# Second pass of an adaptive-norm block: output projection and second norm's transposes one step later

## The chip, the cores and the metric

The kernel runs on one core of a Trainium2 chip. The metric is device microseconds (us) of one execution, the median of several runs. The engines of the core are TensorE (PE in the profile; PEld is its weight load), VectorE (DVE), ScalarE (ACT), GpSimd (POOL) and SyncE (SP, which here only issues DMAs).

## The reference, cut to what matters

```python
# x: (16, 512, 256), 16 blocks of 512 tokens
h = layernorm(x) * (1 + ca) + sa
x = x + ga * causal_attention(h)              # first pass of the kernel
h = layernorm(x) * (1 + cb) + sb              # everything from here on is the second pass
r = rmsnorm(h) * gamma1
q = r @ Wq + bq;  k, v = split(((r @ Wdown + bdown) @ Wup + bup))
att = softmax(q k / 4)                        # for each token, over its 16 heads
h = h + (att v) @ Wo + bo                     # the output projection
r2 = rmsnorm(h) * gamma2                      # the second norm
gate = softmax(r2 @ Wg + bg)
h = h + sum over 8 experts of gate[e] * (r2 @ We[e])
x = x + gb * h
```

Products that must be exact to float32 are made of a high and a low part of each operand (three matmuls in place of one).

## The kernel before, in words

Two passes follow each other. The first does the causal attention, the second all that stands below the comment in the reference. Only the second pass is touched. It works on one block of 512 tokens at a time as a pipeline of five stages over the blocks: in round b the engines do the layernorm of block b+2 (norm), the first products of block b+1 (first), the attention over heads of block b (attention), the output projection and second norm of block b-1 (output), and the experts of block b-2 (experts). `five_stages` (line 733) runs rounds -2 to 17, so at both ends some stages are absent.

A round is cut into 16 steps, `s` from 0 to 15. There is no planner: each engine has a function `a_round` that walks the steps and issues what the engine does in each, in the order written there, and semaphores (`x.wait_ge`) order the engines among each other. So an instruction that waits holds up all behind it on its engine. A table at the head of the file and tests such as `if s == 11` in each engine's functions say at which step a piece stands.

One step of TensorE from 9 to 15 holds, in this order: weighted values of the attention of the step before (`weighted_values`, line 1349), transposed scores (`scores_t`, 1335), one unit of six expert matmuls (`experts_part`, 1447), and last the output stage's piece if the step has one (`output_step`). Steps 0 to 8 have scores (`scores`, 1319) and, from 2 to 7, the first products in their place. The matmuls of `split_products` all carry line 91.

The output stage of block b-1 in a round, before the change:

- POOL multiplies the attention outputs by the inverse sums in steps 8 and 9 (line 1276), which gives `o_t` (in the profile a part of `shared`).
- ACT copies the high parts `o_hi` in step 10 (line 1176); POOL takes the low parts `o_lo` in its step 10 (line 1283).
- PE projects in step 11: 24 matmuls with `wo_hi`, `wo_lo` (line 91), after waits for both parts.
- DVE adds the result to `x2` in step 11 (line 992) and then takes the mean squares (line 944).
- POOL takes the inverse root in its step 12 (line 1240), ACT scales the rows into `hn` in step 13 (line 1115), behind its expert unit of that step (line 1206).
- PE transposes `hn` in step 13 (line 1414).
- ACT takes the high part of the first pair of token tiles in step `H2_AT` = 14 (`h2_high`, line 1185), DVE the low part in the same step (`h2_low`, line 932). The second pair follows in step 0 of the next round, on both engines.
- In step 0 of the next round PE needs the first pair for its first expert unit, and the second pair for the gate logits (`gates`, matmuls with `wg_hi`, line 91).

Beside these, in the last steps DVE does: the copies out of the attention (`keep_outputs`, line 1073) in steps 10, 12, 14 and, at its end, 15; the expert sums (line 1042) in even steps; the layernorm of block b+2 in step 13 (lines 952, 99 to 107, 955, 957), its end in step 14 (line 963) and the mean squares of it in step 15 (line 944); and the first maxima of the next block's scores (line 1050) in step 0. POOL does sums of scaled expert results (line 1248), inverse roots (1240) and, from step 12 to 15, one token tile of the final result in each step (lines 1253, 1257, 1259). ACT does the exponentials (1166), scaled expert results in odd steps (1206), and copies of the next queries and keys (`relay`, 1159) in steps 12, 13 and 14.

The weighted values of step 15 wait for the copy out of the attention in DVE's step 14:

```python
def weighted_values(b, i):          # step 15 has i == 6
    if i % 2 == 0:
        pe.wait_ge(o_kept.sem, o_kept.at(b, i // 2))
```

SP's DMAs of a round are in an order of their own, with waits for semaphores; none stands at a step.

Of the kernel before, what the change touches and what calls it, by code (L numbers as in the profile page):

```python
# [59 lines left out]
VALUES_AT = (3, 4, 5, 6)  # L60
INVERSE_AT = (7, 7, 7, 8, 8, 8, 9, 9)
KEEP_AT = (10, 12, 14, 15)
H2_AT = 14
ADDED_AT = [[], [0]] + [[s] if s % 2 == 0 else [] for s in range(2, ROUND)]
SCALED_AT = [[], [], [1]] + [[s] if s % 2 else [] for s in range(3, ROUND)]
SUMS_AT = [[] for _ in range(ROUND)]
# [20 lines left out]
def split_products(pe, dst, hi, lo, w_hi, w_lo, tiles):  # L87

    steps = [s for t in range(tiles) for s in ((hi(t), w_hi(t)), (hi(t), w_lo(t)), (lo(t), w_hi(t)))]
    for n, (stationary, moving) in enumerate(steps):  # L90
        last = pe.matmul(dst, stationary, moving, start=n == 0, stop=n == len(steps) - 1)  # L91
    return last
# [647 lines left out]
def pass_two(nc, ctx, ps, ident, minus_half, x1_d, mod_d, xf_d, gamma1, wq, bq, wdown, bdown, wup, bup, wo, bo, gamma2,  # L740
# [110 lines left out]
    with nc.Block() as block:  # L851
# [77 lines left out]
        def _(dve):  # L929
# [7 lines left out]
            def mean_squares(b, k, src):  # L937

                for j in range(NT):
                    if k == 1:  # L940
                        dve.wait_ge(xf_done.sem, xf_done.at(b, j + 1))
                    else:
                        dve.wait_ge(x2_done.sem, x2_done.at(b, j // 2 + 1))
                    dve.tensor_tensor_reduce(hn[:, j, :], src[:, j, :], src[:, j, :], 1.0 / D, RMS_EPS, ALU.mult,  # L944
                                             ALU.add, ms[k][:, j:j + 1]).then_inc(ms_done[k].sem, 1)
# [38 lines left out]
                                 k_lo)  # L984

            def output_step(b, s):
                if s == 11:

                    dve.wait_ge(x2_loaded.sem, x2_loaded.at(b, 16))
                    for h in range(2):  # L990
                        dve.wait_ge(wo_done.sem, wo_done.at(b, h + 1))
                        dve.tensor_tensor(x2[:, 2 * h:2 * h + 2, :],
                                          ps[:, A_BANK + WO_AT[h], :].rearrange("p (j d) -> p j d", j=2),
                                          x2[:, 2 * h:2 * h + 2, :], ALU.add).then_inc(x2_done.sem, 1)
                    mean_squares(b, 2, x2)
# [7 lines left out]
            def h2_low(b, h):  # L1003
                dve.wait_ge(h2t_hi.sem, h2t_hi.at(b, h + 1))
                tok = slice(h * D, (h + 1) * D)
                low_part(h2_p[1][:, :, tok], halves(A_BANK + H2T_AT[h]), None, h2_p[0][:, :, tok], h2t_lo)
# [70 lines left out]
            def a_round(b, norm, first, attention, output, experts):  # L1077
                for s in range(ROUND):
                    if attention:
                        for i in SCORES_AT[s]:  # L1080
                            maxima(b, i)
                            if i % 4 == 3:
                                maxima_by_row(b, i // 4)
                        if s in VALUES_AT:
                            values(b, VALUES_AT.index(s))
                        for c in [c for c, at in enumerate(KEEP_AT) if at == s and c < 3]:
                            keep_outputs(b, c, output)
                    if experts and s == 0:
                        h2_low(b - 2, 1)
                    if output and s == H2_AT:  # L1090
                        h2_low(b - 1, 0)
                    if experts:
                        gates_step(b - 2, s)
                    for n in ADDED_AT[s] if experts else ():
                        experts_unit(b - 2, n)
                    if first:
                        first_step(b + 1, s)
                    if norm:
                        norm_step(b + 2, s)
                    if output:  # L1100
                        for n in [n for n, at in enumerate(INVERSE_AT) if at == s]:
                            inverse_sums(b - 1, n)
                        output_step(b - 1, s)
                    if attention and s == KEEP_AT[3]:
                        keep_outputs(b, 3, output)
# [4 lines left out]
        def _(act):  # L1110
            def scaled_rows(b, k, src, done):

                act.wait_ge(rstd_done[k].sem, rstd_done[k].at(b, 1))
                for j in range(NT):
                    act.activation(hn[:, j, :], src[:, j, :], ACT.Copy, scale=rstd[k][:, j:j + 1]) \  # L1115
                        .then_inc(done.sem, 1)
# [44 lines left out]
            def probabilities(b, i):  # L1161
                for u in range(2):
                    act.wait_ge(score_t_done.sem, score_t_done.at(b, 2 * i + u + 1))
                    if u == 0:
                        act.wait_ge(pv_done.sem, pv_done.at(b, i))
                    act.activation(probs[:, u, :], ps[:, S_BANK + u, :], ACT.Exp, scale=SCALE) \  # L1166
                        .then_inc(exp_done.sem, 1)

            def output_step(b, s, first):
                if s == 10:  # L1170
                    if first:
                        act.wait_ge(v_done.sem, v_done.at(b + 2, 4))
                    for t in range(ND):
                        act.wait_ge(o_norm.sem, o_norm.at(b, t + 1))

                        act.activation(o_p[0][:, t, :].rearrange("p (m j k) -> p j m k", j=4, k=TG),
                                       o_t[:, t, :].rearrange("p (j m k) -> p j m k", j=4, k=TG), ACT.Copy) \
                            .then_inc(o_hi.sem, 1)
                if s == 13:
                    scaled_rows(b, 2, x2, h2_done)  # L1180

            def h2_high(b, h):
                act.wait_ge(h2t_done.sem, h2t_done.at(b, h + 1))
                act.wait_ge(moe_done.sem, moe_done.at(b - 1, CH + 4 * (h + 1)))
                act.activation(h2_p[0][:, :, h * D:(h + 1) * D], halves(A_BANK + H2T_AT[h]), ACT.Copy) \
                    .then_inc(h2t_hi.sem, 1)
# [23 lines left out]
            def a_round(b, norm, first, attention, output, experts):  # L1210
                for s in range(ROUND):
# [9 lines left out]
                    if attention and s >= TRANSPOSED_FROM:  # L1221
                        probabilities(b, s - TRANSPOSED_FROM)
                    if output and s == H2_AT:
                        h2_high(b - 1, 0)
# [70 lines left out]
        def _(pe):  # L1295
# [96 lines left out]
                        up_product(ps[:, A_BANK + V_AT[x], :], ND + x).then_inc(v_done.sem, 1)  # L1392

            def output_step(b, s, first, attention):
                if s == 11:
                    pe.wait_ge(o_hi.sem, o_hi.at(b, ND))
                    pe.wait_ge(o_lo.sem, o_lo.at(b, ND))
                    pe.wait_ge(lg_done.sem, lg_done.at(b - 1, 1))
                    if first:
                        pe.wait_ge(v_kept.sem, v_kept.at(b + 2, 4))  # L1400
                    for j in range(NT):
                        tok, h = slice(j * P, (j + 1) * P), j // 2
                        last = split_products(pe, ps[:, A_BANK + WO_AT[h], j % 2 * D:(j % 2 + 1) * D],
                                              lambda t: o_p[0][:, t, tok], lambda t: o_p[1][:, t, tok],
                                              lambda t: wo_p[0][:, t, :], lambda t: wo_p[1][:, t, :], ND)
                        if j % 2:
                            last.then_inc(wo_done.sem, 1)
                if s == 13:
                    pe.wait_ge(h2_done.sem, h2_done.at(b, NT))
                    pe.wait_ge(x2_done.sem, x2_done.at(b, 2))  # L1410
                    for j in range(NT):
                        for t in range(ND):
                            at = (t * 2 + j % 2) * P
                            last = pe.transpose(ps[:, A_BANK + H2T_AT[j // 2], at:at + P], hn[:, j, t * P:(t + 1) * P],  # L1414
                                                ident[:, :])
                        if j % 2:
                            last.then_inc(h2t_done.sem, 1)
# [211 lines left out]
```

## Time and profile before

| | us |
|---|---|
| runs, median (lowest to highest) of 3 | 2390.73 (2388.15 to 2391.42) |
| profiled execution, its own time | 2391.25 |
| profiled execution, span of the trace | 2389.4 |
| TensorE busy | 2032.9 (85%) |
| VectorE busy | 1553.3 (65%) |
| ScalarE busy | 1107.2 (46%) |
| GpSimd busy | 729.0 (31%) |

The mean granted clock of TensorE in this execution is 0.905 of full speed. The second pass begins at about 1200 us. In a timeline each row is an instruction (or a few alike): start, duration, engine, line, operation, out<-in, and in brackets how long the engine was idle just before and what ended that.

### The profile page before, as it was taken

How to read it: one execution, taken by the hardware profiler on the slowest of the kernel's cores; microseconds unless marked ns; L12 is line 12 of the kernel's file. 1: busy time of each engine (PE TensorE's matmuls, PEld its weight loads, DVE VectorE, ACT ScalarE, POOL GpSimd, SP SyncE). 2: the span in 40 equal slices, each digit the busy share in tenths (PEclk: the TensorE clock that was granted, in tenths of full speed). 3: DMA queues.
4: the chain of work that ended last, by engine and by line, in shares of the span. 5: the costliest groups of instructions: out<-in, count | busy, mean ns of one | idle time of the engine just before them, and what ended most of it. 6: DMA issues, size and time to landing. Idle time of an engine off the chain costs nothing.

```text
span 2389.4 us, 38552 instructions
## 1 busy us (share of the span) xinstructions
PE 2032.9 (85%) x14332; PEld 1399.2 (59%) x14332; DVE 1553.3 (65%) x3206; ACT 1107.2 (46%) x2162; POOL 729.0 (31%) x764
## 2 busy tenths in 40 slices
PE   3799999999999999998038789899888989998886
PEld 2566656666566665665025566666666666666654
DVE  4567777776776777765445666667666676676542
ACT  0344454454554445445034555545555455565432
POOL 2112222222222222211110243434444443343345
PEclk8799999999999999999555798989989898898988
DMA  2233333333333333332333444554334345543221
GB/s 59 63 92 100 93 95 91 89 82 80 95 83 97 101 97 94 88 89 55 77 96 94 103 104 105 122 122 115 90 88 112 99 110 122 122 120 84 57 57 38
DMA packets 206026, 219.84 MB, mean 92 GB/s; under 512 B 38968, under 2 KB 145848, under 8 KB 205840
## 3 DMA queue, kind: packets, MB, share of 16 engines
q1 hardware_dynamic: 196880, 208.47, 34.8%
q10 hardware_dynamic: 8960, 8.91, 1.3%
q8 instruction: 114, 1.87, 0.3%
q14 instruction: 72, 0.59, 0.1%
HBM read 56.25 MB, written 25.26 MB: 34 GB/s over the span
## 4 chain that ended last, share of the span: by engine, by line
PE 32%; DVE 9%; ACT 4%; issue 3%; POOL 1%; DMA 1%; SPq 0%; POOLq 0%; ACTq 0%; DVEq 0%
PE ps L1447 12%; PE ps L91 10%; PE ps L1349 3%; PE ps L1335 3%; DVE shared L1001 3%; PE ps L1319 2%; ACT hn L1115 2%; DVE neg_max L1050 2%; PE ps L1299 1%; PE ps L1414 1%; DVE shared L1073 1%; DVE acc L1042 1%; DVE xf L963 1%; ACT scaled L1206 1%; ACT probs L1166 1%
## 5 line engine op out<-in xcount | busy, mean ns | idle before, releaser
L346 DVE TENSOR_REDUCE neg_max<-ps 128x1 f32<-128x512 f32 (+3 forms) x704 | 441.2, 632 | 296.5 <-PE ps L479 292.0
L418 ACT ACTIVATE probs<-ps 128x512 f32<-128x512 f32 (+1 forms) x704 | 387.5, 559 | 498.9 <-PE ps L479 483.7
L479 PE MATMUL ps<-mask_b,ident_b 128*128 128x128 bf16 (+2 forms) x1408 | 362.4, 257 | 0.0
L504 PE MATMUL ps<-q_st,k_st 128*128 128x512 f32 (+3 forms) x1024 | 342.1, 386 | 3.4 <-DMA q_st<-neg_max_t 2.4
L491 PE MATMUL ps<-k_st,q_st 127*128 127x512 f32 (+3 forms) x1024 | 331.9, 376 | 15.2 <-DMA k_st<-e_hi 8.1
L491 PEld LDWEIGHTS ps<-k_st,q_st 127*128 127x128 f32 x1024 | 178.1, 197 | 116.3 <-DVE neg_max L346 72.7
L1447 PE MATMUL ps<-we_hi,h_hi 128*128 128x512 f32 x512 | 238.8, 466 | 6.7 <-DVE acc L1042 5.7
L1248 POOL TENSOR_TENSOR res<-res,scaled 128x256 f32<-128x256 f32 x192 | 143.2, 746 | 309.3 <-ACT scaled L1206 300.1
L1166 ACT ACTIVATE probs<-ps 128x512 f32<-128x512 f32 x256 | 138.9, 594 | 198.5 <-PE ps L1335 197.6
L479 PEld LDWEIGHTS ps<-mask_b,ident_b 128*128 128x128 bf16 x1408 | 137.3, 98 | 156.2 <-issue 87.7
L1447 PE MATMUL ps<-we_lo,h_hi 128*128 128x512 f32 x512 | 215.8, 421 | 0.0
L1447 PE MATMUL ps<-we_hi,h_lo 128*128 128x512 f32 x512 | 213.7, 417 | 0.0
L1050 DVE TENSOR_REDUCE neg_max<-ps 128x4 f32<-128x512 f32 x256 | 164.0, 682 | 52.0 <-PE ps L1319 52.0
L516 PE MATMUL ps<-probs,v_aug 128*32 128x512 f32 (+3 forms) x2048 | 193.1, 450 | 0.1
L504 PEld LDWEIGHTS ps<-q_st,k_st 128*128 128x128 f32 x1024 | 178.6, 199 | 9.5 <-ACT probs L418 4.9
L435 POOL TENSOR_TENSOR o_t<-o_t,proj 128x512 f32<-128x512 f32 x32 | 40.9, 1278 | 351.8 <-DVE proj L331 351.8
L1240 POOL TENSOR_TENSOR rstd<-ms,minus_half 128x4 f32<-128x4 f32 x48 | 51.5, 1073 | 262.4 <-DVE ms L944 144.0
L1319 PEld LDWEIGHTS ps<-k_fin,q_fin 64*128 64x128 f32 x1024 | 81.7, 213 | 84.9 <-issue 76.4
L449 POOL TENSOR_TENSOR qk_rot<-rot_a,rot_b 128x512 f32<-128x512 f32 x64 | 82.0, 1282 | 158.9 <-DVE rot_b L297 158.9
L1319 PE MATMUL ps<-k_fin,q_fin 64*128 64x128 f32 x1024 | 103.6, 314 | 31.3 <-DVE neg_max L1050 17.6
L331 DVE RECIPROCAL proj<-proj 128x128 f32<-128x128 f32 x128 | 119.7, 939 | 13.0 <-DMA proj<-o_raw 12.8
L1447 PEld LDWEIGHTS ps<-we_hi,h_hi 128*128 128x128 f32 x512 | 103.4, 202 | 39.4 <-DVE acc L1042 8.1
(193 smaller groups left out, 4145.2 us busy)
## 6 DMA issues: line engine op xcount, KB each, us to landing
q_st<-e_hi SPq DMA_DIRECT2D x128, 128.0 KB, 2.6
k_st<-e_hi SPq DMA_DIRECT2D x128, 128.0 KB, 2.7
q_stage<-q_hi SPq DMA_DIRECT2D x64, 256.0 KB, 3.9
k_stage<-t_hi SPq DMA_DIRECT2D x64, 256.0 KB, 6.2
shared<-shared SPq DMA_DIRECT2D x128, 128.0 KB, 3.7
x_in<-in_L_attn_x_dram ACTq DMA_DIRECT2D x16, 512.0 KB, 3.9
k_st<-e_lo SPq DMA_DIRECT2D x64, 128.0 KB, 2.8
q_st<-e_lo SPq DMA_DIRECT2D x64, 128.0 KB, 2.8
```

The lines of the kernel that those rows point to most:

```text
L91: last = pe.matmul(dst, stationary, moving, start=n == 0, stop=n == len(steps) - 1)
L346: dve.tensor_reduce(neg_max[:, width - 1, 4 * g + h:4 * g + h + heads], ps[:, S_BANK + s % 2, 0:heads * width * P] .rearrange("p (h n) -> ...
L418: act.activation(probs[:, first:first + heads * width * P], ps[:, ST_BANK + n % 2, 0:heads * width * P], ACT.Exp, scale=SCALE) \
L479: return pe.matmul(dst.rearrange("p (h n) -> p h n", h=heads)[:, :, first:first + P], ident_b[:, :], mask_b[:, which:which + 1, :].broadca ...
L491: pe.matmul(dst[:, k * n:(k + 1) * n], q_st[0:KS_ROWS, 4 * g + h + k, qb * P:n], k_st[0:KS_ROWS, 4 * g + h + k, 0:n], start=k == 0, stop=F ...
L504: pe.matmul(dst[:, k * cols:(k + 1) * cols], k_st[0:M_ROW + 1, 4 * g + h + k, kb * P:(kb + 1) * P], q_st[0:M_ROW + 1, 4 * g + h + k, kb * ...
L516: last = pe.matmul(ps[32 * j:32 * j + 32, PV_BANK, kb * P:S], v_aug[:, par, kb, 4 * g + j, :], probs[:, first:first + width], start=kb == ...
L1050: dve.tensor_reduce(neg_max[:, i // 4, 16 * u + 4 * (i % 4):16 * u + 4 * (i % 4) + 4], ps[:, S_BANK + u, :].rearrange("p (k n) -> p k n", ...
L1166: act.activation(probs[:, u, :], ps[:, S_BANK + u, :], ACT.Exp, scale=SCALE) \
L1248: pool.tensor_tensor(res[:, j, :], res[:, j, :], scaled[:, m % 2, :], ALU.add).then_inc(added.sem, 1)
L1319: last = pe.matmul(ps[:, S_BANK + u, cols], q_fin[rows, i, cols], k_fin[rows, i, cols], start=True, stop=True)
L1447: last = pe.matmul(ps[:, MOE_BANK + n % 2, :], *steps[k], start=k == 0, stop=k == len(steps) - 1)
```

## The change

The constant of the first pair's high and low parts goes from 14 to 15. DVE's addition and mean squares go from step 11 to 12, ACT's high parts `o_hi` from 10 to 11, PE's projection from 11 to 12 and PE's transposes of `hn` from 13 to 14. POOL's low parts `o_lo` (step 10) and inverse root (step 12) and ACT's scaled rows (step 13) stay where they are in the code, and so do all DMAs.

```diff
-H2_AT = 14
+H2_AT = 15
...
             def output_step(b, s):
-                if s == 11:
+                if s == 12:
 
                     dve.wait_ge(x2_loaded.sem, x2_loaded.at(b, 16))
...
             def output_step(b, s, first):
-                if s == 10:
+                if s == 11:
                     if first:
                         act.wait_ge(v_done.sem, v_done.at(b + 2, 4))
...
             def output_step(b, s, first, attention):
-                if s == 11:
+                if s == 12:
                     pe.wait_ge(o_hi.sem, o_hi.at(b, ND))
                     pe.wait_ge(o_lo.sem, o_lo.at(b, ND))
...
-                if s == 13:
+                if s == 14:
                     pe.wait_ge(h2_done.sem, h2_done.at(b, NT))
                     pe.wait_ge(x2_done.sem, x2_done.at(b, 2))
```

## Rows read from the trace of the kernel before

**Rows 1.** The page: granted TensorE clock in 40 slices, tenths of full speed.
```profile
PEclk8799999999999999999555798989989898898988
```

**Rows 2.** Windows: stretch, length, busy PE, PEld, DVE, ACT, POOL, granted clock, DMA.
```profile
1740.00:1775.00 35.00, 29.71 (x218) 21.03 (x216) 18.59 (x57) 16.32 (x35) 19.20 (x24) 0.80 0.13 35
```

**Rows 3.** Timeline, TensorE: first matmul of the output projection in three rounds.
```profile
1400.79 0.36 PE L91 MATMUL ps<-wo_hi,o_hi 128*128 128x256 f32 x1 [2.06 <-issue]
...
1742.86 0.36 PE L91 MATMUL ps<-wo_hi,o_hi 128*128 128x256 f32 x1 [2.06 <-issue]
...
2221.12 0.55 PE L91 MATMUL ps<-wo_hi,o_hi 128*128 128x256 f32 x1 [2.06 <-issue]
```

**Rows 4.** Chain that ended last, by time: start, length, what (around two projections).
```profile
1809.61 2.07 issue
1811.68 3.08 PE ps L91 x24
...
1817.57 0.64 PE ps L1349 x16
...
1877.30 2.06 issue
```

**Rows 5.** Timeline, TensorE: transposes and first gate matmul of two rounds.
```profile
1755.61 1.09 PE L1414 MATMUL ps<-ident,hn 128*128 128x128 f32 x8 [2.52 <-ACT hn L1115]
...
1769.93 0.39 PE L91 MATMUL ps<-h_hi,wg_hi 128*8 128x512 f32 x1 [0.44 <-DVE h_lo L932]
...
1822.91 1.09 PE L1414 MATMUL ps<-ident,hn 128*128 128x128 f32 x8 [2.52 <-ACT hn L1115]
...
1834.28 0.40 PE L91 MATMUL ps<-h_hi,wg_hi 128*8 128x512 f32 x1 [2.02 <-DVE h_lo L932]
```

**Rows 6.** Timeline, ScalarE: output stage and its expert unit in one round.
```profile
1807.58 0.63 ACT L1176 ACTIVATE o_hi<-shared 128x512 fp32r<-128x512 f32 x1 [0.99 <-POOL shared L1276]
...
1809.65 0.84 ACT L1206 ACTIVATE scaled<-ps,gate 128x256 f32<-128x256 f32 x2 [0.46 <-PE ps L1447]
...
1821.17 1.70 ACT L1115 ACTIVATE hn<-x,rstd 128x256 f32<-128x256 f32 x4
...
1826.18 0.60 ACT L1185 ACTIVATE h_hi<-ps 128x512 fp32r<-128x512 f32 x1
```

**Rows 7.** Timeline, GpSimd, same round.
```profile
1809.07 2.50 POOL L1283 TENSOR_TENSOR o_lo<-shared,o_hi 128x512 fp32r<-128x512 f32 x2
...
1816.95 1.02 POOL L1240 TENSOR_TENSOR rstd<-ms,minus_half 128x4 f32<-128x4 f32 x1 [3.81 <-DVE ms L944]
...
1821.38 1.18 POOL L1240 TENSOR_TENSOR rstd<-ms,minus_half 128x4 f32<-128x4 f32 x1 [1.00 <-DVE ms L955]
...
1828.24 0.74 POOL L1259 TENSOR_TENSOR res<-res,shared 128x256 f32<-128x256 f32 x1
```

**Rows 8.** Timeline, VectorE: one row of the round before, then same round.
```profile
1762.41 1.66 DVE L963 SCALAR_TENSOR_TENSOR xf<-xf,rstd,mod_bc 128x256 f32<-128x256 f32 x4
...
1816.79 0.68 DVE L1073 COPY shared<-ps 128x512 f32<-128x512 f32 x1
...
1818.46 1.40 DVE L952 BATCH_NORM_STATS2 bn<-xf 128x6 f32<-128x256 f32 x4
1819.90 0.50 DVE L99 TENSOR_TENSOR mv<-bn 128x4 f32<-128x4 f32 x1
1820.32 0.15 DVE L100 TENSOR_TENSOR mv<-bn 128x4 f32<-128x4 f32 x1
...
1821.20 1.67 DVE L957 SCALAR_TENSOR_TENSOR xf<-xf,mv,mod_bc 128x256 f32<-128x256 f32 x4
...
1828.34 2.11 DVE L963 SCALAR_TENSOR_TENSOR xf<-xf,rstd,mod_bc 128x256 f32<-128x256 f32 x4
```

**Rows 9.** Timeline, TensorE: projection and gates of the last round with attention.
```profile
2280.14 0.36 PE L91 MATMUL ps<-wo_hi,o_hi 128*128 128x256 f32 x1 [2.07 <-issue]
...
2304.43 0.40 PE L91 MATMUL ps<-h_hi,wg_hi 128*8 128x512 f32 x1
```

## The prediction

> **What bounds the kernel now.** I began with the page: in the second pass (the right half of the slices) TensorE is granted 8 to 9 tenths of its clock [rows 1], so some stretches run at half speed. The windows put these in the second half of a round: the mean clock there is 0.80 [rows 2]. The timeline of TensorE then shows why. Rounds are alike: the first matmul of the output projection comes 12 rounds apart at 1400.79 and 2221.12, so a round takes 68.36 us, and each time TensorE has stood idle for 2.06 us [rows 3]. The chain of waits counts that idle time as its own ("issue"), so nothing else is the limit there [rows 4]. In the same round the transposes wait 2.52 us for the scaled rows, and the gate matmuls wait 0.44 or 2.02 us for the low part of the second pair [rows 5]. In all 16 rounds the first two waits have these lengths, to 0.1 us, but for the first wait of the two end rounds (1.42 and 6.45) and the second of the first (2.76). TensorE, held by waits of the output stage, is the bound.
>
> The clock is the other half of the loss. From the end of step 11's experts to the gates takes 24.67 us (1809.61 to 1834.28) where the clock stays full, and 29.13 us (1740.80, that is 1742.86 less its wait, to 1769.93) where it falls to the lower level, 1.2 GHz, after the waits [rows 3 to 5]. From gates to the next end of step 11 takes 39.68 us after a 0.44 us wait (1769.93 to 1809.61) and 43.02 after a 2.02 us wait (1834.28 to 1877.30) [rows 4, 5]: 3.35 us lost to the half clock. After the 14 projection waits of 2.06 the clock fell 10 times, after the 15 transposes waits of 2.52 9 times, after the gate waits of 2.0 six times in six.
>
> **The change, step by step.** I call E the end of step 11's experts, W the end of the projection.
>
> *Projection.* It gains a step of cover (2.8 us: 1814.76, where the projection ends, to 1817.57 [rows 4]), but `o_hi` moves too and now stands behind ScalarE's expert unit, which ends at E + 0.88 (1809.65 + 0.84) [rows 6]. Two copies of 0.63 that overlap a little: E + 1.9, the first done at E + 1.45. POOL's `o_lo`, unmoved in code, waits for each; the two take 2.50 [rows 7]: E + 4.0. The projection starts at E + 4.05 and so still waits 1.3 us; in front of it stands work that came behind it before. It takes 3.08 us at full clock [rows 4]: W = E + 7.13. Queued behind `o_lo` are POOL's expert sums of step 11; they end before W, and ScalarE needs them two steps on, so they cost nothing. The moved steps issue no DMA, and no SP wait names a moved piece but `o_lo`, a round later.
>
> *Transposes.* Scaled rows are ready 2.46 us after step 13's experts (1820.41 to 1822.87 [rows 4, 6]); one more step of 2.8 covers that. The inverse root is no later: mean squares end at W + 2.03 (1816.79, the copy behind them, less 1814.76), the root takes 1.02 [rows 7, 8], against experts at W + 2.75. So 2.52 goes to zero; transposes end at W + 6.6.
>
> *What is late next.* The weighted values of step 15 wait for VectorE's copy of step 14, which stands behind the layernorm of step 13. The layernorm takes 4.4 us (1818.46 to 1822.87) [rows 8] and now starts right at W + 2.03. There it meets POOL's result sums. The trace shows what that costs: an operation on two SBUF inputs took 0.50 where the next of its kind took 0.15, and four scalings took 2.11 where another round has 1.66, each beside a POOL operation of 0.74 on SBUF; VectorE got in about 0.55 after that had started [rows 7, 8]. Of the layernorm's small operations three now fall on POOL's three sums, where one did: 0.8 more. It ends at W + 7.2, the copy (0.6) at W + 7.8, and TensorE has waited 1.2.
>
> *Last part.* From the start of that step to the end of the next round's first experts takes TensorE 5.5 us (transposes' end 1824.00 to the gate wait's start 1832.26 is 8.26, less a step) [rows 5]: W + 13.3. ScalarE's high part of the first pair comes 2.78 us into the step (1826.78 less 1824.00) [rows 5, 6]: W + 10.6. VectorE does its two expert sums (0.9), the four scalings, the low part (0.6, now here and no longer a step earlier), and then the tail that took 3.83 from the end of the scalings to the gates (1830.45 to 1834.28) [rows 5, 8]. Unhindered that gives W + 10.6 + 0.6 + 3.9 = W + 15.1, a gate wait of 1.8. But POOL now has a stream of sums here from W + 7 to W + 14, seven operations without a pause. The trace does not show VectorE against such a stream. Bounds: no hindrance (W + 15.1), or all four scalings held until the stream's end and the tail after it (W + 19.6). I take turn by turn: POOL's root waited only 0.16 (1.18 for 1.02) amid four VectorE operations that went on at full pace [rows 7, 8], so a waiting engine is let in between two operations of the other. A turn is then about 0.95 (0.55 and 0.4), the scalings take 3.6 from W + 8.7 to W + 12.3, and two of the mean squares are held, 0.6 together: gates at W + 12.3 + 0.6 + 3.9 + 0.6 = W + 17.4, a wait of about 2.8 with 1.2 more ahead of the first experts. E to gates is 24.5.
>
> A page of the Trainium skill, "SBUF — State Buffer", section "Who interferes with whom", says that a VectorE instruction with two SBUF inputs contends with a GpSimd instruction that reads SBUF, and that the later one blocks until the first is done. The 0.50 and the 2.11 agree in kind; the waits measured here are parts of the 0.74. By that rule with full waits the gates would come at about W + 18.5, and the sum below would be 13 us longer.
>
> *Sum.* A wait of 2.8 is nearest to the 2.52 and 2.02 waits; the three kinds together lost the clock in 25 of 35 cases, about 0.7. A round is 24.5 + 39.7 + 0.7 x 3.35 = 66.5 against 68.36: 1.85 less, 22 us in 12 rounds. The four other rounds lack the layernorm or the experts beside it. The last with attention takes 26.36 from E (2278.07) to gates (2304.43) [rows 9]; there W + 7.13 and W + 12.2 (no wait but the projection's) give 19.4: 7 saved. The one before it also has no layernorm on VectorE, by the same working about 7. The first and the last projection round drop most of their 2.76 and 2.52 transposes waits and a little of the work behind, 3 each. Together 20. So 42 us off the profiled execution's own 2391.25 (1.85 above its span, 0.5 above the median): **2349**.
>
> **Rivals.** *Clock kept, POOL no hindrance beyond the layernorm.* Gates at W + 15.1, wait 1.8, under every wait that lost the clock. For it: no row shows the mean squares slowed. Against: the scalings were. A round is 22.2 + 39.7 = 61.9, 6.4 less; 77 + 20 = 97 off: 2294.
>
> *POOL's stream goes first.* Gates at W + 19.6, clock lost each time: 26.7 + 43.0 = 69.7, 1.4 more a round; with the 20 at the ends the time is 2388, no change. For it: POOL's next operation follows 0.1 after the last. Against: the root let in amid VectorE's.
>
> *Slower: the clock falls a second time in each round.* The place is step 15, where the wait of 1.2 follows transposes and small matmuls. Price: transposes to gates took 14.32 with the clock lost and 11.37 without [rows 5], so 2.95. A round with both losses is 24.5 + 2.95 + 43.0 = 70.5, 26 us more in twelve; the ends then give back 11: 2406. It decides from eight such rounds on. Against: every wait counted above that lost the clock was 2.0 or longer.
>
> *The step buys nothing at the projection,* since `o_hi` moves along: then 0.7 less is saved a round, inside the forecast's spread.
>
> **How the numbers follow.** The forecast (2325 to 2370) has 0.45, the kept clock 0.27 (2285 to 2325), POOL first 0.13, slower 0.10; 0.05 is for what I have not seen. The range 2296 to 2390 leaves out the low end of the kept-clock case, a part of POOL first and the slower case. About 0.2%, 4.8 us, is what a measurement of this kernel can tell from no change. Faster: the first two, half of the third and a part of the rest, 0.81; same 0.08; slower 0.11.
>
> **What would show it.** Right: the projection's wait about 1.3, the transposes' wait gone, a new wait of about 1.2 before step 15's weighted values put down to the copy at line 1073, scalings (line 963) at 3 us or more for four in every round, a gate wait of 2 to 3.5 us put down to line 932. Wrong: the transposes still waiting for scaled rows, or a wait at ScalarE's copies; scalings at 1.7 and a granted clock of 1.00 in the second half of the rounds would be the first rival, 0.80 and less there the slower one.

## The result, and the profile after

The changed kernel takes 2332.89 us, the median of four runs (2331.9 to 2334.24), against 2389.44 (2387.89 to 2391.42) for the kernel before beside it: a ratio of 0.9764, 95% interval 0.9747 to 0.9781. It is faster. The profiled execution took 2331.9 with a span of 2330.1, so it is 1 us below the median; the mean granted clock rose from 0.905 to 0.928. The prediction was 2349, and the range (2296 to 2390) holds the result, which says little, as it is 94 us wide and reaches from near the first rival's 2294 to no change at all.

The page of the changed kernel, busy times and granted clock in 40 slices:

```profile
PE 1978.9 (85%) x14332; PEld 1358.3 (58%) x14332; DVE 1589.9 (68%) x3206; ACT 1104.1 (47%) x2162; POOL 735.5 (32%) x764
...
PEclk7799999999999999999755699999999999999998
```

The instructions are as many as before, and TensorE is busy 54 us less (1978.9 for 2032.9): no work was taken away, but the same matmuls run faster, and the eights in the right half of [rows 1] have become nines. VectorE is busy 37 us more (1589.9 for 1553.3). Both numbers have their place in one round.

The windows of the second half of one round, which stood at 0.80 in [rows 2], and of the stretch behind it:

```profile
1785.00:1815.00 30.00, 23.31 (x198) 16.69 (x197) 23.38 (x60) 17.12 (x37) 20.07 (x24) 0.94 0.12 30
1815.00:1850.00 35.00, 34.31 (x246) 24.74 (x244) 26.00 (x44) 19.80 (x39) 9.35 (x11) 1.00 0.75 183
```

The timeline of TensorE in the same round: projection, transposes, step 15's weighted values, gates, and the transposes of the first norm that follow two steps later.

```profile
1787.07 0.36 PE L91 MATMUL ps<-wo_hi,o_hi 128*128 128x256 f32 x1 [1.37 <-issue]
...
1795.48 1.04 PE L1414 MATMUL ps<-ident,hn 128*128 128x128 f32 x8
...
1798.22 0.65 PE L1349 MATMUL ps<-probs,v_aug 128*32 128x128 f32 x16 [1.69 <-DVE shared L1073]
...
1799.54 0.79 PE L1447 MATMUL ps<-we_hi,h_hi 128*128 128x512 f32 x1
...
1807.57 0.40 PE L91 MATMUL ps<-h_hi,wg_hi 128*8 128x512 f32 x1 [2.30 <-DVE h_lo L932]
...
1813.77 1.09 PE L1299 MATMUL ps<-ident,hn 128*128 128x128 f32 x8 [1.33 <-ACT hn L1115]
```

Against [rows 3, 5] the projection's wait is 1.37 for 2.06, the transposes wait for nothing, a new wait of 1.69 stands before step 15's weighted values, and the gates wait 2.30. These lengths hold for the projection (1.36 to 1.37) and the transposes in all twelve full rounds; the gate waits there are 2.24 to 2.59. What TensorE waits for is now VectorE. The chain that ended last, from the projection to the gates (start, length, what), has little else in it:

```profile
1785.69 1.37 issue
1787.07 3.10 PE ps L91 x24
...
1790.19 0.69 DVE x L992
...
1792.25 1.33 DVE bn L952 x4
...
1793.61 0.47 DVE mv L99
...
1794.27 0.70 DVE mv L103
...
1795.15 0.65 DVE mv L107
...
1795.90 1.67 DVE xf L957 x4
1797.56 0.60 DVE shared L1073
1798.16 0.40 DVE acc L1042
...
1798.99 3.62 DVE xf L963 x4
1802.61 0.60 DVE h_lo L932
...
1806.91 0.61 DVE h_lo L932
1807.52 0.04 issue
1807.57 1.55 PE ps L91 x6
```

From 1790.19 to 1807.52 every piece is VectorE's, with some 0.5 of gaps. Beside the small operations at lines 99 to 107 and the 3.62 at line 963, GpSimd runs its sums (timeline):

```profile
1793.32 0.74 POOL L1253 TENSOR_TENSOR res<-res,acc 128x256 f32<-128x256 f32 x1
1794.20 0.74 POOL L1257 TENSOR_TENSOR res<-res,gate_bc 128x256 f32<-128x256 f32 x1
1795.02 0.74 POOL L1259 TENSOR_TENSOR res<-res,shared 128x256 f32<-128x256 f32 x1
...
1798.98 0.73 POOL L1253 TENSOR_TENSOR res<-res,acc 128x256 f32<-128x256 f32 x1
1799.78 0.80 POOL L1257 TENSOR_TENSOR res<-res,gate_bc 128x256 f32<-128x256 f32 x1
1800.66 0.79 POOL L1259 TENSOR_TENSOR res<-res,shared 128x256 f32<-128x256 f32 x1
1801.42 0.91 POOL L1253 TENSOR_TENSOR res<-res,acc 128x256 f32<-128x256 f32 x1
```

Four scalings in 3.62 are 0.9 each where [rows 8] have 1.66 for four, and a sum starts every 0.8 to 0.9: one operation of the one engine, one of the other. The page "SBUF — State Buffer" of the Trainium skill, section "Who interferes with whom", says that an instruction of VectorE with two SBUF inputs contends with one of GpSimd that reads SBUF, and that the lock on the ports they share is exclusive. The trace agrees: ahead of the scalings the operations held at lines 99, 103 and 107 (0.47, 0.70, 0.65) end at 1794.08, 1794.97 and 1795.80, the GpSimd sums beside them at 1794.06, 1794.94 and 1795.76. It also shows that between two instructions of the one engine the other is let in.

**The sum by rounds.** From the projection that starts at 1398.14 to the one at 2175.69, twelve rounds on, a round takes 64.80 us against 68.36: 42.8 us saved. The spans differ by 59.3, so the rounds at the ends saved the other 16.5. Eight of the twelve rounds take 64.27 to 64.32 us, the other four 65.6 to 65.9. Now compare a round of before at full clock: the stretch from E to the gates without half clock (24.67) and the stretch after it without half clock (39.68) make 64.35 [rows 4, 5]. Such a round never occurred in the kernel before, as the half clock always took the one or the other stretch. **At full clock the rounds of the two kernels are equally long.** If the 0.7 and the 2.5 of removed waits have come back as VectorE's time beside GpSimd (the thin sums below test that), what the change gained in these rounds is, on balance, half clock avoided and nothing else. That is theory A below; its rival B is that the removed waits themselves are the gain.

### The profile page after: what moved, and what is told of

It is laid out like the page before. It is cut to its first block and busy times, and to the rows that moved or that the text cites. A ratio compares the mean times of both kernels' runs of the same rounds, so it can differ in the third digit from the quotient of the medians.

```text
span 2330.1 us, 38552 instructions
## 1 busy us (share of the span) xinstructions
PE 1978.9 (85%) x14332; PEld 1358.3 (58%) x14332; DVE 1589.9 (68%) x3206; ACT 1104.1 (47%) x2162; POOL 735.5 (32%) x764
## 5 line engine op out<-in xcount | busy, mean ns | idle before, releaser
L1447 PE MATMUL ps<-we_hi,h_hi 128*128 128x512 f32 x512 | 232.3, 454 | 10.8 <-DVE acc L1042 7.6
L1447 PE MATMUL ps<-we_lo,h_hi 128*128 128x512 f32 x512 | 210.6, 411 | 0.0
L1042 DVE SCALAR_TENSOR_TENSOR acc<-ps,gate,acc 128x256 f32<-128x256 f32 x192 | 92.2, 480 | 58.5 <-PE ps L1447 54.0
```

The lines of the kernel that those rows point to most:

```text
L1447: last = pe.matmul(ps[:, MOE_BANK + n % 2, :], *steps[k], start=k == 0, stop=k == len(steps) - 1)
```

## The experiments

Median and ratio to the kernel before of the same job (its medians lie between 2388.14 and 2394.58), and the mean of twelve full rounds in the profile:

| | us | ratio (95%) | a round |
|---|---|---|---|
| before, waits filled | 2343.09 | 0.9789 (0.9767 to 0.9812) | 64.79 |
| after, `o_hi` early | 2329.75 | 0.9727 (0.97 to 0.9755) | 65.36 |
| after, thin sums (result left incomplete) | 2291.17 | 0.9579 (0.9544 to 0.9614) | 61.45 |
| projection alone | 2368.67 | 0.9896 (0.9871 to 0.992) | 67.39 |
| `o_hi` early, filled | 2303.83 | 0.963 (0.9594 to 0.9667) | 62.72 |
| projection alone, filled | 2351.05 | 0.9844 (0.9793 to 0.9895) | 64.80 |
| transposes alone | 2344.95 | 0.9798 (0.9754 to 0.9841) | 65.41 |
| norm early | 2283.92 | 0.9549 (0.9513 to 0.9586) | 61.36 |
| after, once more | 2334.45 | 0.9763 (0.9734 to 0.9791) | 64.8 |
| after, filled | 2329.74 | 0.9742 (0.971 to 0.9775) | 64.32 |
| after, step 15 filled | 2334.36 | 0.9778 (0.9751 to 0.9805) | 64.88 |
| norm early, filled | 2275.32 | 0.9512 (0.9483 to 0.954) | 60.36 |

"Filled" means that TensorE multiplies constants into a bank that is written anew before it is read, just ahead of a wait, so that it is idle for less of it. No step is moved by that.

### The kernel before, its three waits filled

Six matmuls ahead of the projection's wait, seven into another bank ahead of the transposes' (the other waits of these two go ahead of them), six ahead of the gates':

```diff
+for _ in range(6):
+    pe.matmul(ps[:, A_BANK + 1, :], wq_p[0][:, 0, 0:P], we_p[0][:, 0, 0:NB], start=True, stop=True)
 pe.wait_ge(o_hi.sem, o_hi.at(b, ND))
...
+for _ in range(7):
+    pe.matmul(ps[:, A_BANK + 2, :], wq_p[0][:, 0, 0:P], we_p[0][:, 0, 0:NB], start=True, stop=True)
 pe.wait_ge(h2_done.sem, h2_done.at(b, NT))
...
+for _ in range(6):
+    pe.matmul(ps[:, A_BANK + 1, :], wq_p[0][:, 0, 0:P], we_p[0][:, 0, 0:NB], start=True, stop=True)
 pe.wait_ge(h2t_lo.sem, h2t_lo.at(b, 2))
```

> The kernel before, no step moved; only matmuls of constants (results overwritten, never read) stand in TensorE's queue in front of its three waits: 6 before the projection's, 7 before the transposes', 6 before the gates'. Theory A, the gain is the clock's: at full clock a round of before is 24.67 + 39.68 = 64.4 us, as long as one of after (64.3 to 65.9), so keeping the clock up without moving anything gives nearly the whole gain: about 2345 us. Theory B, the gain is the waits that were taken away: filling them leaves the time at 2385 to 2395.

Measured: 2343.09 us (2340.02 to 2346.63). Its windows in the second half of a round, and TensorE's timeline of that round (line 1400 is the filling, line 1418 the transposes):

```profile
1785.00:1815.00 30.00, 26.85 (x232) 19.18 (x230) 19.45 (x58) 16.17 (x36) 17.93 (x23) 1.00 0.09 27
```

```profile
1784.62 1.32 PE L1400 MATMUL ps<-we_hi,wq_hi 128*128 128x512 f32 x5
...
1786.67 0.36 PE L91 MATMUL ps<-wo_hi,o_hi 128*128 128x256 f32 x1 [0.73 <-POOL o_lo L1283]
...
1797.90 1.09 PE L1418 MATMUL ps<-ident,hn 128*128 128x128 f32 x8 [0.88 <-ACT hn L1115]
...
1809.27 0.40 PE L91 MATMUL ps<-h_hi,wg_hi 128*8 128x512 f32 x1 [0.63 <-DVE h_lo L932]
```

The output stage starts no earlier in its round than before: from the first filling matmul to the projection it is 2.05 (1784.62 to 1786.67), the whole wait of [rows 3], and the transposes still hang on the scaled rows. Yet the clock is 1.00 where it was 0.80, and the twelve rounds take 64.79 on the mean (nine 64.4, three 65.9 to 66.1): 42.8 us saved, as much as the change saves there, without a single step moved. The nine also bear out the 64.35 that was put together above. Theory A holds.

### The change with ScalarE's `o_hi` back in step 10

```diff
-                if s == 11:
+                if s == 10:
```

> The change with the high parts of the attention output (ScalarE) put back to step 10, so that POOL's low parts are early again while the projection stays in step 12. If the chain from the projection's end to the gates (17.4 us) sets the round, the 1.36 us wait goes and each of 12 rounds is 1.3 us shorter, with the ends 16 to 20 us: about 2315. Rival, the round's end hangs on ScalarE's or POOL's own queue and not on the projection: no change, 2330 to 2336.

Measured: 2329.75 us (2325.66 to 2335.59); the expectation missed. TensorE's timeline:

```profile
1726.49 0.28 PE L91 MATMUL ps<-wo_hi,o_hi 128*128 128x256 f32 x1
...
1746.96 0.60 PE L91 MATMUL ps<-h_hi,wg_hi 128*8 128x512 f32 x1 [2.59 <-DVE h_lo L932]
```

The projection waits no more, as expected, but the gates wait 2.6 in eleven of twelve rounds, and the first of their matmuls takes 0.60 where the one above took 0.40: half clock. Rounds take 64.0 to 68.8.

The same with six filling matmuls ahead of the gates and three ahead of the first norm's transposes:

> As e2 (high parts back in step 10), with matmuls of constants (overwritten, never read) in front of two waits: 6 before the gates', 3 before those for the first norm's rows in step 2. Theory, e2 did take 1.3 us off the chain, and the half clock after its longer gate wait (2.58 us, lost in 11 of 12 rounds) took it back: with the clock kept a round is 64.3 - 1.36 = 62.9 to 63.1 us against 65.36 of e2, 29 us less: about 2301. Rival, another wait takes the 1.3 us back: 2324 to 2334 as e2.

Measured: 2303.83 us (2302.14 to 2304.66), every round 62.7. So `o_hi` is worth 1.6 a round (64.3 less 62.7) at full clock, and 2.6 a round of clock had eaten it in the kernel without filling.

### The change with GpSimd's three sums of the result on 4 of 256 columns

The other 252 columns of the result are left out; all waits and signals stay.

```diff
-pool.tensor_tensor(res[:, j, :], res[:, j, :], acc[:, j, :], ALU.add).then_inc(...)
+pool.tensor_tensor(res[:, j, 0:4], res[:, j, 0:4], acc[:, j, 0:4], ALU.add).then_inc(...)
...
```

> The change with POOL's three result sums per token tile done on 4 of 256 columns (the rest of the result is left out), all waits and signals kept. Theory, VectorE's scalings and layernorm are held by POOL's operations on SBUF: scalings 1.66 in place of 3.62, layernorm 4.0 in place of 5.3, gates at 14.5 in place of 17.4 after the projection, 35 us less: about 2296. Rival, VectorE's own queue sets the gates whatever POOL does: 2328 to 2336.

Measured: 2291.17 us (2285.73 to 2303.63). VectorE's and TensorE's timelines:

```profile
1776.33 0.16 DVE L107 SCALAR_TENSOR_TENSOR mv<-mv 128x4 f32<-128x4 f32 x1
...
1779.71 1.66 DVE L963 SCALAR_TENSOR_TENSOR xf<-xf,rstd,mod_bc 128x256 f32<-128x256 f32 x4
```

```profile
1769.05 0.36 PE L91 MATMUL ps<-wo_hi,o_hi 128*128 128x256 f32 x1 [1.36 <-issue]
...
1786.60 0.39 PE L91 MATMUL ps<-h_hi,wg_hi 128*8 128x512 f32 x1 [1.82 <-DVE h_lo L932]
```

The scalings are back at 1.66 for four and the small operation of the layernorm at 0.16 for 0.64. From the projection's start to the gates it is 17.55 for 20.50, 2.95 less, and eleven of twelve rounds take 61.3, 3.0 less than 64.3. GpSimd's sums cost VectorE those 3 us in each round; that is where the removed waits went. Thin sums in the kernel before were not run; the full-clock round of [rows 8] shows 0.45 held at its scalings (2.11 for 1.66), so some of the 3 us was there already.

### The two halves of the change

The projection one step later, with the transposes and the first pair's parts where they were:

```diff
-H2_AT = 15
+H2_AT = 14
...
-                if s == 14:
+                if s == 13:
                     pe.wait_ge(h2_done.sem, h2_done.at(b, NT))
```

> Half of the change: projection, its high parts and VectorE's addition one step later as in the change, transposes back in step 13 and the first pair's parts in step 14. The transposes wait 2.5 us again; weighted values of step 15 wait no more. At full clock the gates come 17.3 us after the projection's end, as with the whole change, so theory A (time is the clock's) expects 2335 to 2350 with more half clock than the whole change; theory B (each wait removed counts) expects the 2.5 us of the transposes back in every round: 2333 + 12 x 2.5 + 5 = 2368.

Measured: 2368.67 us (2364.64 to 2372.61), the number of theory B. TensorE's timeline and the windows:

```profile
1745.27 1.78 PE L1414 MATMUL ps<-ident,hn 128*128 128x128 f32 x8 [2.51 <-ACT hn L1115]
```

```profile
1736.00:1766.00 30.00, 24.35 (x184) 17.08 (x184) 19.40 (x57) 14.14 (x31) 17.20 (x22) 0.83 0.12 30
```

The transposes wait 2.51 again and run at half clock (1.78 for 1.04); the mean round is 67.39. Theory A's number had supposed that the clock is mostly kept; whether the clock or the wait made the 67.39, this kernel alone can't tell. So the same with the waits of the transposes (7 matmuls) and of the gates (6) filled:

> As e4 (projection later, transposes not), with 7 matmuls of constants before the transposes' wait and 6 before the gates'. Theory A, e4 was slow by its half clock (rounds of 65.3 to 71.3 us, 67.39 on the mean) and not by the 2.5 us wait itself: rounds of 64.4 to 65.5, about 2340. Theory B, the wait itself costs its 2.5 us: no change from e4, 2362 to 2373.

Measured: every round 64.80, 2.6 less, with the transposes still waiting for the same scaled rows (0.88 behind the filling). The profiled span is 2342.7, near what theory A expected; the median of 2351.05 is higher, and the runs spread from 2344.52 to 2361.99, which the one profile does not explain. In the rounds it is the clock, not the wait.

The other half, projection and `o_hi` back a step, transposes and parts of the first pair as in the change:

> The other half of the change: transposes one step later and the first pair's parts in the last step, projection, its high parts and VectorE's addition as before. The projection waits 2.06 us again; the transposes wait no more; the gates wait about 3 us. If the halves add up, e4's ratio (0.990) and this one's multiply to the whole change's 0.976: 0.986, about 2357. Theory A: full-clock rounds would be 63 us, but the clock falls after the 2.06 wait as before (1.5 us each) and after some gate waits: 2340 to 2365.

Measured: 2344.95 us (2335.53 to 2348.94). The projection waits 2.06 again and runs at half clock in ten of twelve rounds, the transposes don't wait, the gates wait 2.5 to 2.6, and behind that the clock falls in five of the twelve. Multiplied, the halves give 0.9896 x 0.9798 = 0.970, the whole is 0.976: the parts do not quite add.

At full clock this half alone is the better kernel: from the projection to the gates it takes 21.23 (1592.80 to 1614.03) and from the gates to the next projection 41.74 (1749.68 to 1791.42), both at a granted clock of 1.00. That makes 62.97, an estimate, as no round has both stretches, and 1.3 less than the 64.3 of the whole change. So the transposes' wait by itself is worth some 1.4 a round, and moving the projection with `o_hi` gives it back: here W comes 5.1 after the end of step 11's experts (1590.76 to 1595.88), in the changed kernel 7.2 (1782.95 to 1790.16), and the gates wait for VectorE in both. That this later start of VectorE's chain is the whole of the 1.3 is not shown. In this kernel the clock then takes 2.4 a round (65.41 less 62.97).

### Once more, and filled

The changed kernel as it is, and with six filling matmuls ahead of the gates and three ahead of the first norm's transposes:

> The changed kernel unaltered, as the control of e10 and e11 on the same chip: ratio to before 0.976, rounds of 64.3 us with three to five of 65.5 to 66.

> The changed kernel with 6 matmuls of constants (overwritten, never read) before the gates' wait and 3 before the wait for the first norm's rows. Theory: what the clock still costs after the change is 1.3 to 1.6 us in four of twelve rounds, behind those waits; with them filled all rounds take 64.2 to 64.3 us and the time falls by 5 to 7 us against e9. The half clock of step 15 stays, and costs nothing. Rival: the 1.5 us come from elsewhere (a load, VectorE): no change from e9.

Measured: 2334.45 us (2333.01 to 2338.51) and 2329.74 (2328.72 to 2331.32). All twelve rounds of the second take 64.28 to 64.35, those of the first 64.3 but for four of 65.6 to 65.9, as in the first profile. The half clock that the change leaves is worth about 5 us; the ranges do not overlap, the intervals of the ratios do. At the ends the filling costs something: one round there, in which the gates need not wait, takes 56.5 for 52.9.

### Was the clock kept behind the gates because it had fallen in step 15?

In the changed kernel step 15 runs at half clock in ten of twelve rounds after its new wait (the row at 1799.54: 0.79 where the round at full clock has 0.50, at 1410.46), and in none of these did the clock fall behind the gate wait. So, with nothing else filled, six matmuls of constants ahead of the wait in step 15:

```diff
+if attention and output and s == 15:
+    for _ in range(6):
+        pe.matmul(ps[:, A_BANK + 1, :], wq_p[0][:, 0, 0:P], we_p[0][:, 0, 0:NB], start=True, stop=True)
 if attention and s > TRANSPOSED_FROM:
     weighted_values(b, s - TRANSPOSED_FROM - 1)
```

> The changed kernel with six matmuls of constants ahead of TensorE's wait for the copy out of the attention in step 15 (a wait of 1.69 us behind which step 15 ran at half clock in ten of twelve rounds); no other wait is filled. Step 15 should then stay at full clock in all twelve rounds, and the gate wait, no longer shortened by a slow TensorE, be 2.6 in all of them. The question is why the clock was mostly kept behind the gate wait. Theory S: it was kept because the half clock had already come, for nothing, in step 15. In the changed kernel and its repetition the clock held behind the gates in 19 of 19 rounds with half clock in step 15, and fell in 2 of 5 without; with o_hi early it fell in 11 of 11 without and held in the one with; with the transposes alone in 5 of 12 without. By S it falls behind the gates in a good half of the rounds here (18 of 28 in the cases without), at 1.3 to 2.6 us each, so rounds of 65 to 66 on average for 64.80 and a time of 2335 to 2347 us: step 15 is faster and the kernel is slower. Rival T: the gate wait after the change is harmless by itself, whatever step 15 did; then the clock falls behind it in 1 or 2 of 12 rounds as before, the mean round stays at 64.6 to 64.9, and the time at 2330 to 2335.

Measured: 2334.36 us (2333.98 to 2341.25). Step 15 is at full clock in all twelve rounds and the gate wait is 2.57 to 2.59 in all. TensorE's first gate matmul in one of the ten rounds that kept the clock and one of the two that lost it:

```profile
1808.31 0.39 PE L91 MATMUL ps<-h_hi,wg_hi 128*8 128x512 f32 x1 [2.58 <-DVE h_lo L932]
...
1936.90 0.60 PE L91 MATMUL ps<-h_hi,wg_hi 128*8 128x512 f32 x1 [2.58 <-DVE h_lo L932]
```

Theory S, which was formed on the earlier counts, falls: two of twelve, where it expected a good half. Its rival's numbers came, 64.88 a round and no change in the time. This also tests the half clock of step 15 by itself: with it or without, the kernel takes the same time.

### A version that removes both: the wait for `o_hi` and the scalings among GpSimd's sums

`o_hi` back in step 10; the layernorm of the block two on (and GpSimd's root for it) in step 11 in place of 13 and its scalings in 13 in place of 14, ahead of GpSimd's stream; in step 0 VectorE's low part of the second pair ahead of the first maxima:

```diff
             def norm_step(b, s):
-                if s == 13:
+                if s == 11:
...
-                if s == 14:
+                if s == 13:
...
                 for s in range(ROUND):
+                    if experts and s == 0:
+                        h2_low(b - 2, 1)
                     if attention:
```

> The change with the high parts back in step 10, VectorE's layernorm two steps earlier (step 11, where VectorE was idle, and POOL's root with it), its scalings one step earlier (13), and the low part of the second pair ahead of the first maxima. If VectorE's work between the projection and the gates, stretched by POOL, is the bound, scalings move ahead of most of POOL's sums (1.7 to 2.4 us for four in place of 3.62), weighted values of step 15 wait less, gates come at 14 in place of 17.4 us after the projection, and a round is 59.5 to 61 us: 2265 to 2290. Rival, ScalarE's copies or the loads of the layernorm's rows hold the same chain: 2300 and more.

Measured: 2283.92 us (2283.23 to 2285.78). VectorE's scalings and TensorE's projection and gates:

```profile
1773.34 1.67 DVE L963 SCALAR_TENSOR_TENSOR xf<-xf,rstd,mod_bc 128x256 f32<-128x256 f32 x4
```

```profile
1767.56 0.28 PE L91 MATMUL ps<-wo_hi,o_hi 128*128 128x256 f32 x1
...
1785.55 0.40 PE L91 MATMUL ps<-h_hi,wg_hi 128*8 128x512 f32 x1 [1.70 <-DVE h_lo L932]
```

The scalings take 1.67 and the gates wait 1.70. Four rounds take 60.3 to 60.4, eight 61.7 to 62.0 with some half clock. With four filling matmuls ahead of the gates and three ahead of the first norm's transposes:

> e8 with 4 matmuls of constants before the gates' wait and 3 before the wait for the first norm's rows. Eight of e8's twelve rounds took 61.7 to 62.0 us and four 60.3; if the 1.6 us are the clock's, all take 60.3: 12 to 15 us less than e8, about 2270.

Measured: 2275.32 us (2271.84 to 2277.71), all rounds 60.3 to 60.4. This version beats both kernels: 4.9% under the one before, 2.5% under the changed one of the same job. Against the 62.7 with `o_hi` early and filled, the moved layernorm and the low part are worth 2.4 a round together (62.72 less 60.36); they were not run apart.

## Why the prediction was right or wrong, step by step

**Projection: right.** A wait of 1.3 was forecast, 1.36 to 1.37 came; it ends at W = 1790.16, and the gates come 17.41 later, where 17.4 was forecast.

**Transposes: right.** The wait of 2.52 is gone in all twelve rounds.

**What is late next: right in place, a little short.** The layernorm takes 5.4 (1792.17 to 1797.57) for the forecast 5.2, with three of its small operations held (0.47, 0.70 and 0.65 in the chain, 0.16 or 0.17 with thin sums), and the new wait is 1.69 for 1.2. The second wait of 1.2, ahead of the first experts, came (1.16) in two of the twelve rounds, the two in which step 15 kept full clock.

**Last part: right.** Turn by turn, the scalings take 3.62 for the forecast 3.6. One mean square was held for 0.5, where two for 0.6 were forecast. The gate wait is 2.24 to 2.59 for 2.8. The rival that GpSimd's stream goes first (W + 19.6) is out, as W + 17.41 came, and the W + 18.5 given for full waits did not come either. The half of the first rival by which the stream does not hinder is out too: thin sums show the 3 us that it costs.

**The clock: the step that failed.** The prediction took the gate wait for as dangerous as the waits it is nearest to in length, lost the clock in 0.7 of the rounds and charged 0.7 x 3.35 = 2.3 a round. Measured: behind the gate wait the clock fell in one round of twelve, and in three others behind the next wait, the 1.33 before the first norm's transposes. That is 64.80 less 64.30, some 0.5 a round. The 1.8 between, in twelve rounds, is the 21 us by which the twelve rounds beat the forecast of 22. What stood in the prediction without being said is that its own full-clock round, 24.5 + 39.7 = 64.2, is no shorter than that of before, 24.67 + 39.68: all of the gain in these rounds had to come through the clock, so the one term taken by likeness was the whole of it. And its cases tied the kept clock to an unhindered VectorE, so that none was made for what came, a hindered VectorE at full clock (2349 less 12 x 2.3 is 2321).

**The ends.** 20 forecast, 16.5 measured. The transposes of the first and the last projection round still wait 1.64 and 2.23, where most of 2.76 and 2.52 was to go. Against the 2391.25 of the profiled execution before: 59.35 saved for 42 forecast; the misses of the rounds and of the ends go opposite ways.

**The slower rival: its event came, its price did not.** In ten of twelve rounds step 15 runs at half clock after the new wait of 1.69; the argument against it, that every wait counted had been 2.0 or longer, did not hold. The windows of the stretch from the transposes to the gates, in a round without and in one with it:

```profile
1406.00:1419.00 13.00, 7.55 (x74) 5.18 (x73) 12.50 (x29) 7.42 (x16) 10.82 (x14) 1.00 0.01 2
1795.00:1808.00 13.00, 9.01 (x73) 6.07 (x72) 12.40 (x28) 7.35 (x15) 10.87 (x14) 0.87 0.01 1
```

The clock is 1.00 in the one and 0.87 in the other, TensorE is busy 1.5 longer, and both rounds take 12.09 from the transposes to the gates (1406.56 to 1418.65, 1795.48 to 1807.57). VectorE is busy for 12.4 to 12.5 of these 13 us and sets when the gates can start, so a slow TensorE only fills its own wait; the kernel with step 15 filled takes no less time. The 2.95 that the prediction charged for this came from rounds in which TensorE was the limit there.

## What to carry to other kernels

Before you cost a removed wait, add up a round at full clock before and after: if they are equal, the change can gain only through the clock, and that is the term to work out. Where half clock follows waits, try multiplying constants ahead of the wait in the unchanged kernel first; here that alone gave 2.1%, and it tells how much of a gain is the clock. Take a change of two parts apart in the same way: here, at full clock, one part gave back what the other gained. A two-input operation of VectorE beside a stream of GpSimd sums takes turns with it operation by operation, so long chains of VectorE are better placed ahead of such a stream than in it.

## What the runs showed of the hardware that was not expected

- The length of a wait does not tell whether the clock falls behind it. Gate waits of 2.0 lost it six times in six before the change; those of 2.24 to 2.59 once in twelve after it and twice in twelve with step 15 filled (2.58 each); those of 2.6 at the same place with `o_hi` early eleven times in eleven, and those of 2.5 to 2.6 with the transposes alone five times in twelve. The 1.33 wait of the first norm lost it in three of twelve rounds after the change, in three of twelve in the filled kernel before, in three with step 15 filled, in one with thin sums and in eight with the norm early.
- Nor does it look like chance: in the changed kernel and in its repetition the rounds of 65.6 to 65.9 are the same four of the twelve, the third, sixth, ninth and eleventh. What decides it these runs leave open; that step 15 ran at half clock is not it.
- Operations on four elements are held as long as large ones: 0.64 and 0.70 for 0.16 and 0.17 beside GpSimd sums of 0.74, so the layernorm with its seven small ones took 1 us more than before. With the norm early, one of them (line 99) took 1.11 to 1.27 in six rounds, each time to the end of a GpSimd `o_lo` of 1.3 beside it.
- GpSimd pays too: its sums take 0.79 to 0.91 in the stream beside the scalings, 0.72 to 0.75 elsewhere.
